# A graph network kernel: first-layer rows weighted while loading, inverse roots taken from the replicated degrees, and the stages between load and message passing reordered

## The diff under test

- The clearing of the count matrix is shared: ACT clears one half, POOL the other, and POOL then writes the diagonal, which DVE wrote before in the rounds of the load stage.
- The load stage's pipeline gets two more rounds: PE multiplies the normalised columns of each group with the first layer's weights, and ACT copies the products to an SBUF tile. The wait for the weights and the splitting of one of them move from DVE's third round to its fifth.
- The count stage has no start and windows stages of its own any more: DVE computes the windows at the head of the count stage itself. The products of message weights that the degree stage made are made there too, by PE and ACT.
- The degree stage keeps the first group only: four blocks' degrees are turned, rooted and inverted. The rest of the inverse roots is made in the first dense layer: DVE picks the degrees of 21 blocks with the identity, ACT roots them; DVE scales the stored products of a group by its column of inverse roots, in place of PE's product of that layer. The inverse roots along the free axis are made by ACT (root) and DVE (reciprocal, halves of a group) from the degrees, which every partition already holds.
- In the rounds that make the node tables, each engine's parts stand in another order, and the second bf16 part is made one round later.

```diff
-        dinv_nm = left[:, 0:BLOCKS]
-        w3_turned = left[:, P:2 * P]
-        dinv_rows = left[0:BLOCKS, 2 * P:3 * P]
+        dinv_nm = sb("dinv_nm", [P, BLOCKS])
         stats = sb("stats", [P, BLOCKS, 6])
+        w3_turned = stats[:, :, :].rearrange("p b s -> p (b s)")[:, 0:P]
+        weighted = dinv
+        degree_squares = h_fm
+        on_diagonal = shared[:, :].bitcast(U8)[:, 0:(BLOCKS - 1) * (COLS + P)].rearrange("p (b c) -> p b c", c=COLS + P)[:, :, 0:P]
...
             turn = made + (5 if gain else 3)
             return {"made": made, "from": rows_from, "gain": gain, "tables": tables, "final": final,
                     "norm": made + 2, "gained": made + 3, "turn": turn, "split": turn + 1,
-                    "last": turn + 1 if tables else turn}
+                    "last": turn + 2 if tables else turn}
...
-            rounds(nodes, *first, (nodes["norm"], shift_of), *[(nodes["gained"], gain_of)] * nodes["gain"],
-                        (nodes["turn"], add_x if nodes["final"] else copy_columns),
-                        *[(nodes["split"], left_of)] * nodes["tables"], *head)
+            rounds(nodes, (nodes["norm"], shift_of), *first, *[(nodes["gained"], gain_of)] * nodes["gain"],
+                        (nodes["turn"], add_x if nodes["final"] else copy_columns), *head,
+                        *[(nodes["split"], left_of)] * nodes["tables"])
...
+            def second_of(n, b, nb):
                 act.wait_ge(left_ready, n + 1)
                 act.activation(dst_stage[:, b:b + nb, 1, :], group(left_over[:, n % 2, 0:nb * P]), ACT.Copy).then_inc(second_parts, 1)
...
-            rounds(nodes, (nodes["norm"], normalise), *[(nodes["split"], parts_of)] * nodes["tables"], *head, (nodes["made"], root))
+            rounds(nodes, *[(nodes["split"] + 1, second_of)] * nodes["tables"], (nodes["norm"], normalise),
+                   *[(nodes["split"], parts_of)] * nodes["tables"], *head, (nodes["made"], root))
...
-            rounds(nodes, *[(nodes["gained"], shift_rows)] * nodes["gain"], *[(nodes["split"], third), (NG, clear)] * nodes["tables"], *head)
+            rounds(nodes, *[(nodes["gained"], shift_rows)] * nodes["gain"], *[(nodes["split"] + 1, third), (NG, clear)] * nodes["tables"], *head)
...
-            rounds(nodes, *[(nodes["turn"], turn)] * (not nodes["final"]), *[(nodes["split"], products)] * nodes["tables"], *head)
+            rounds(nodes, *head, *[(nodes["turn"], turn)] * (not nodes["final"]), *[(nodes["split"], products)] * nodes["tables"])
...
-        DIAG_STEPS = 4
+        CLEARED_BY_ACT = BLOCKS * COLS // 8
         rows_in = node_stages(0, x_nm)
+        rows_in["last"] = rows_in["turn"] + 2
...
-                act.activation(shared[:, :], ones[:, 0:1].to_broadcast([P, BLOCKS * COLS // 4]), ACT.Copy,
+                act.activation(shared[:, 0:CLEARED_BY_ACT], ones[:, 0:1].to_broadcast([P, CLEARED_BY_ACT]), ACT.Copy,
                                scale=0.0).then_inc(counts_cleared, 1)
-                nodes_on_act(rows_in, act)
+
+                def weighted_out(n, b, nb):
+                    act.wait_ge(products_ready, n + 1)
+                    act.activation(weighted[:, cols(b, nb)], bank[4 + n % 2][:, 0:nb * P], ACT.Copy).then_inc(weighted_ready, 1)
+
+                nodes_on_act(rows_in, act, (rows_in["turn"] + 2, weighted_out))
...
+                pool.memset(shared[:, CLEARED_BY_ACT:], 0.0).then_inc(diagonal_set, 1)
+                pool.wait_ge(diagonal_set, 1)
+                pool.wait_ge(counts_cleared, 1)
+                pool.tensor_copy(on_diagonal, ident[:, :].unsqueeze(1).to_broadcast([P, BLOCKS - 1, P]))
+                pool.tensor_copy(counts[:, BLOCKS - 1, cols(BLOCKS - 1, 1)], ident[:, :])
...
-                    if n == 2:
+                    if n == 4:
                         split_features_weights()
-                    if n == 3:
+                    if n == 5:
                         negate_bias()
-                    if n >= NG - DIAG_STEPS:
-                        step_of = n - (NG - DIAG_STEPS)
-                        diagonal(step_of * BLOCKS // DIAG_STEPS, (step_of + 1) * BLOCKS // DIAG_STEPS)
...
+                def first_products(n, b, nb):
+                    if n == 0:
+                        pe.wait_ge(loaded, 16 * WEIGHT_LOADS)
+                    pe.wait_ge(columns_ready, n + 1)
+                    if n >= 2:
+                        pe.wait_ge(weighted_ready, n - 1)
+                    for t in range(nb):
+                        last = pe.matmul(bank[4 + n % 2][:, t * P:(t + 1) * P], h_fm[:, cols(b + t, 1)], wg[:, 0, :],
+                                         start=True, stop=True)
+                    last.then_inc(products_ready, 1)
+
+                nodes_on_pe(rows_in, pe, (rows_in["turn"] + 1, first_products))
...
         def count_windows(dve, link):
-
-
-            dve.tensor_scalar(win_word[:, :], win_lo_i[:, :], 2, None, ALU.logical_shift_right)
+            link(dve.tensor_scalar(win_lo[:, :], lo_all[:, :], pass_off[:, 0:1], float(NODES), ALU.add, ALU.min))
+            link(dve.tensor_copy(win_lo_i[:, :], win_lo[:, :]))
+            dve.tensor_tensor(rel[:, :].rearrange("p (c t) -> p c t", t=TPC),
+                              dst_f[:, :].rearrange("p (c t) -> p c t", t=TPC),
+                              win_lo[:, :].unsqueeze(2).to_broadcast([P, CHUNKS, TPC]), ALU.subtract)
+            link(dve.tensor_scalar(pass_off[:, :], pass_off[:, :], float(WIN), None, ALU.add))
+            dve.tensor_scalar(win_word[:, :], win_lo_i[:, :], 2, None, ALU.logical_shift_right).then_inc(windows_ready, 1)
...
+                count_windows(dve, Chain(dve, dve_done))
...
+                pe.transpose(bank[4][:, 0:P], w3[:, :], ident[:, :]).then_inc(turned, 1)
+                pe.wait_ge(columns_ready, 1)
+                pe.matmul(bank[5][:, 0:P], w3_turned[:, :], u1b[:, :], start=True, stop=True).then_inc(products_ready, 1)
+                pe.wait_ge(columns_ready, 2)
+                pe.matmul(bank[4][:, P:P + 1], u1b[:, :], b3_col[:, :], start=True, stop=False)
+                pe.matmul(bank[4][:, P:P + 1], w3u1b[:, :], b2_col[:, :], start=False, stop=True).then_inc(products_ready, 1)
...
-        edge_passes("count", count_engines)
+        with nc.Fori(0, passes):
+            with phase("count") as block:
+                count_engines(block)
...
         with phase("degree") as block:
-
-
             @block.tensor
             def _(pe):
-                for b in range(BLOCKS):
-                    last = pe.matmul(bank[0][:, b:b + 1], deg[0:1, cols(b, 1)], ones[0:1, 0:1], start=True, stop=True)
+                b, nb = GROUPS[0]
+                for t in range(nb):
+                    last = pe.matmul(bank[0][:, t:t + 1], deg[0:1, cols(b + t, 1)], ones[0:1, 0:1], start=True, stop=True)
                 last.then_inc(columns_done, 1)
-                pe.transpose(bank[7][:, 0:P], w3[:, :], ident[:, :]).then_inc(turned, 1)
-                pe.wait_ge(inverted, 1)
-                pe.transpose(bank[6][0:BLOCKS, P:2 * P], dinv_nm[:, 0:BLOCKS], ident[:, :]).then_inc(pe_done, 1)
-                pe.wait_ge(spread, 1)
-                for n, (b, nb) in enumerate(GROUPS):
-                    for t in range(nb):
-                        last = pe.matmul(bank[n][:, t * P:(t + 1) * P], ident[0:BLOCKS, b + t:b + t + 1].to_broadcast([BLOCKS, P]),
-                                         dinv_rows[:, :], start=True, stop=True)
-                    last.then_inc(pe2_done, 1)
-                    if n == 0:
-                        pe.wait_ge(columns_ready, 1)
-                        pe.matmul(bank[7][:, 2 * P:3 * P], w3_turned[:, :], u1b[:, :], start=True, stop=True).then_inc(products_ready, 1)
-                    if n == 3:
-                        pe.wait_ge(columns_ready, 2)
-                        pe.matmul(bank[7][:, P:P + 1], u1b[:, :], b3_col[:, :], start=True, stop=False)
-                        pe.matmul(bank[7][:, P:P + 1], w3u1b[:, :], b2_col[:, :], start=False, stop=True).then_inc(products_ready, 1)
 
             @block.scalar
             def _(act):
+                b, nb = GROUPS[0]
+                act.wait_ge(columns_done, 1)
+                act.activation(dinv_nm[:, b:b + nb], bank[0][:, 0:nb], ACT.Sqrt, bias=1.0).then_inc(columns_rooted, 1)
                 convert(act, 0, True)
-                act.wait_ge(columns_done, 1)
-                act.activation(dinv_nm[:, :], bank[0][:, 0:BLOCKS], ACT.Sqrt, bias=1.0).then_inc(act_done, 1)
-                act.wait_ge(turned, 1)
-                act.activation(w3_turned[:, :], bank[7][:, 0:P], ACT.Copy).then_inc(columns_ready, 1)
-                act.wait_ge(pe_done, 1)
-                act.activation(dinv_rows[:, :], bank[6][0:BLOCKS, P:2 * P], ACT.Copy).then_inc(spread, 1)
-                for n, (b, nb) in enumerate(GROUPS):
-                    act.wait_ge(pe2_done, n + 1)
```

(128 more changed lines are left out.)

3 lines of the change are left out of this document (removed).

## What the kernel has to compute

```python
h = jnp.maximum(_layernorm(x, axis=-1), 0.0)

def gcn_layer(x, W, b, src, dst, num_nodes):          # three of them
    h = x @ W
    deg = jnp.zeros((num_nodes,), dtype=h.dtype).at[dst].add(1.0) + 1.0
    dinv = jax.lax.rsqrt(deg)
    coef = dinv[src] * dinv[dst]
    msg = h[src] * coef[:, None]
    agg = jnp.zeros_like(h).at[dst].add(msg)
    agg = agg + h * (dinv * dinv)[:, None]
    return agg + b

x = x + three_gcn_layers(h)                            # relu after the first two
h = jnp.maximum(_layernorm(x, axis=-1), 0.0)
for _ in range(3):                                     # message passing
    m_in = jnp.concatenate([h[src], h[dst], edge_attr], axis=-1)
    m = _mlp(m_in, msg_w1, msg_b1, msg_w2, msg_b2, msg_w3, msg_b3)
    agg = jax.ops.segment_sum(m, dst, num_segments=n)
    upd = _mlp(jnp.concatenate([h, agg], axis=-1), upd_w1, upd_b1, upd_w2, upd_b2, upd_w3, upd_b3)
    h = _layernorm(h + upd, ln_g, ln_b)
return x + h
```

## Baseline

| | before |
|---|---|
| time, median of 3 runs | 2373.5 us (2370.36 to 2373.94) |
| profiled execution: its time / its span | 2374.72 us / 2373.1 us |
| mean granted TensorE clock | 0.829 of full |
| PE / PEld busy | 1891.7 us (80%) / 1429.1 us (60%) |
| DVE / ACT / POOL busy | 1148.9 (48%) / 727.9 (31%) / 1388.1 us (58%) |
| load ends, count loop starts | 43.1 us, 55.7 us |
| degree stage starts; first dense product | 307.1 us; 338.4 us |
| last dense product; first work of the message steps | 673.2 us; 722.0 us |

### One profiled run, no edit

The page is one execution under the profiler, slowest core; times in us unless marked ns, Lnnn a source line. Parts: engine busy times, 40 slices in busy tenths (PEclk is TensorE's granted clock), DMA queues, the critical chain, the costliest instruction groups (busy, mean ns, idle before and its releaser), DMA issues. The chain is left out here.

```text
span 2373.1 us, 45419 instructions
## 1 busy us (share of the span) xinstructions
PE 1891.7 (80%) x11166; PEld 1429.1 (60%) x11166; DVE 1148.9 (48%) x3557; ACT 727.9 (31%) x1382; POOL 1388.1 (58%) x1436
## 2 busy tenths in 40 slices
PE   1666689999976888878885788888885888888887
PEld 1333365454554676767674667667774777777775
DVE  6999933534242344444443344444443344444443
ACT  5666634444341222222221122222221121111111
POOL 0333314434016777777773777777774777777774
PEclk9888869999986788888886788887886787778877
DMA  2000014443015545555543455555552454454442
GB/s 60 0 0 0 0 38 116 118 120 94 1 51 131 123 127 133 126 134 130 131 114 81 123 130 128 130 130 131 130 130 73 120 127 124 126 126 125 125 124 61
DMA packets 231863, 236.82 MB, mean 100 GB/s; under 512 B 77378, under 2 KB 198668, under 8 KB 231796
## 3 DMA queue, kind: packets, MB, share of 16 engines
q1 hardware_dynamic: 191860, 154.12, 24.3%
q0 software_dynamic: 39936, 81.87, 15.0%
HBM read 201.32 MB, written 34.51 MB: 99 GB/s over the span
## 5 line engine op out<-in xcount | busy, mean ns | idle before, releaser
L1575 POOL DMA_INDIRECT shared<-src_table,idx x1248 | 1184.3, 949 | 448.7 <-issue 345.2
L1624 ACT ACTIVATE shared<-bank,b_col 128x512 f32<-128x512 f32 x312 | 214.2, 686 | 869.6 <-PE bank L1715 868.1
L1715 PE MATMUL bank<-ident,shared 128*128 128x128 f32 x1248 | 288.6, 324 | 213.2 <-DMA shared<-src_table,idx 211.0
L1724 PE MATMUL bank<-w,shared 128*128 128x128 f32 x2496 | 428.8, 328 | 0.0
L1734 PEld LDWEIGHTS bank<-shared 128*128 128x128 f32 x2496 | 396.9, 241 | 29.5 <-DVE shared L1430 15.6
L1715 PEld LDWEIGHTS bank<-ident,shared 128*128 128x128 f32 x1248 | 191.0, 161 | 364.3 <-DMA shared<-src_table,idx 287.4
L1734 PE MATMUL bank<-shared 128*128 128x39 f32 x2496 | 390.3, 317 | 21.0 <-DVE shared L1450 17.0
L1724 PEld LDWEIGHTS bank<-w,shared 128*128 128x128 f32 x2496 | 391.8, 239 | 0.0
L1450 DVE TENSOR_TENSOR shared<-bank,b_neg 128x512 f32<-128x512 f32 x312 | 215.4, 690 | 250.7 <-PE bank L1724 248.4
L1708 PE MATMUL bank<-shared,w1c_pair 96*128 96x512 bf16 x624 | 222.7, 443 | 40.9 <-DMA shared<-edge_table 40.9
L1413 DVE COPY idx<-src_sb 128x4 int32 (+1 forms) x312 | 63.0, 205 | 378.2 <-PE bank L1715 346.5
(11 more groups left out here) (208 smaller groups left out, 2057.2 us busy)
## 6 DMA issues: line engine op xcount, KB each, us to landing
shared<-edge_table SPq DMA_DIRECT2D x312, 192.0 KB
shared<-dst_short SPq DMA_DIRECT2D x312, 117.0 KB
shared<-src_table,idx POOLq DMA_INDIRECT x1248
edge_table<-x_nm SPq DMA_DIRECT2D x104, 128.0 KB, 2.4
shared<-dst_table SPq DMA_DIRECT2D x312, 29.2 KB
x_nm<-in_edge_q SPq DMA_DIRECT2D x13, 512.0 KB, 3.6
edge_table<-x_nm SPq DMA_DIRECT2D x104, 64.0 KB, 1.9
dst_table<-shared SPq DMA_DIRECT2D x47, 96.0 KB
```

Of the source, the lines that this page charges most:

```text
L1575: pool.indirect_dma_start(out=rows[:, j, :], out_offset=None, in_=src_old, in_offset=bass.IndirectOffsetOnAxis(ap=idx[:, j:j + 1].bitcast( ...
L1624: act.activation(r1[:, k % 2, :], z[k % 2][:, :], ACT.Relu, bias=b1_col[:, 0:1]).then_inc(relu1_done, 1)
L1715: ins = pe.matmul(z[k % 2][:, t * P:(t + 1) * P], rows[:, k * TPC + t, :], ident[:, :], start=False, stop=(t == TPC - 1), is_transpose=True)
L1724: ins = pe.matmul(y[k % 2][:, t * P:(t + 1) * P], r1[:, k % 2, t * P:(t + 1) * P], w2[:, :], start=True, stop=True)
```

## Measured

Change in run time: -0.75%.

The kernel takes 2355.4 us (median of 8 runs, 2345.28 to 2360.08) against 2370.6 us (8 runs, 2365.94 to 2373.94): ratio 0.9925, 95% interval 0.9906 to 0.9944. It is faster: the medians lie 15.2 us apart, and the ratio makes it 0.75% or about 18 us, at most half of the 35.5 us forecast. The profiled execution took 2352.8 us, its span is 2351.2 us, 21.9 us less than the span before.

What follows compares the result with a forecast made beforehand. Bound by chains across engines and stage boundaries, then by PE in the dense layers. Savings of 23 + 6 + 2.5 + 3 + 4 less 3 us of stalls gave 35.5 us: 2338 us forecast, range 2325 to 2352.

Steps and rivals of the forecast that it cites:

- The degree stage: From the degree stage's start to the first dense product: fewer one-column matmuls and a shorter chain, 23 us less of 31.3.
- Stage boundaries: Before and after the windows: two stage boundaries with a memset go, 1.6 us of idle time each, 3 us saved.
- The table rounds: Rounds that make the node tables: bound by serial waits, so reordering each engine's parts saves 4 us.
- The first dense layer: Layer one: six products of rows go, 6 us of PE time saved; PE stalls behind DVE's pick cost 3 us.
- the rival to the slower side: Layer one: DVE late by 1.6 us for every block, 25 blocks cost 40 us, kernel 2378 us; slower: chance 0.02.
- The load stage: Load stage: halved ACT clearing starts rounds early; the wait for weights and two more rounds take back most; 2.5 us saved.

## Afterwards

### Why the prediction was half right and missed its range

The main cause: the kernel became faster because the degree stage no longer makes all inverse roots between barriers (31.3 us before and 7.2 after, from its start to the first dense product), and it gained at most half of the 35.5 us forecast because the load stage grew by 12.9 us where it was to shrink by 2.5. The first half of this is read from the two traces; the second was also tested, by undoing its two causes.

- **The degree stage: right.** The prediction said that 50 one-column matmuls and the spreading of the roots make up a serial chain, and that 23 us go. From the stage's start to the first dense product it took 31.3 us before and 7.2 after: 24.1 us less.
- **Stage boundaries: right.** 3 us were forecast for the two stages that vanish ahead of the count loop; 2.9 us went.
- **The table rounds: right.** 4 us were forecast from the reordering of serial waits; the stretch from the last dense product to the message steps fell from 49.0 to 44.3 us. No run undid the reordering alone, so only the size is confirmed.
- **The first dense layer: right in kind, mis-sized.** The prediction took off 6 us of products and put 3 us on stalls behind DVE's new work, 3 us less in all. The trace shows 5.0 us for the products (the next product started 0.95 us after a full group's) and 4.9 us of stalls, and the layer, from its first product to the first rows of the next, took 104.48 us instead of 105.33: 0.9 us less. DVE's reciprocal took 6.8 ns a column, just under the estimate of 7 to 13, DVE was not late for every block, and the rival to the slower side did not come about.
- **Luck in the dense layers.** The whole stretch of dense layers fell by 8.4 us, and 7.5 of them passed at the two changes from one layer to the next, where the change alters no instruction (14.5 and 13.8 us before, 10.4 each after). There DVE scales columns by the inverse roots, with two inputs from SBUF. Before, POOL's splitting of features fell on that time, some of these operations took 2.0 to 2.6 us, and PE ran slower behind them; after, POOL was waiting for a load and they took 0.7. With ACT's clearing put back alone, POOL's work fell there again, and the two changes of layer took 16.8 and 15.0 us. This is read from the traces and no run tested it. So the profiled execution of the kernel as changed had a good alignment, which hides part of the miss in its span.
- **The load stage: the step that failed.** The prediction said that halving ACT's clearing lets the rounds start early, that the wait for the weights and the two new rounds take most of it back, and that 2.5 us stay. The stage took 12.9 us more. Two things were left out.
  - First, what POOL's half does to DVE. With POOL clearing 10,138 words in 8.54 us, DVE's first cast took 9.34 us instead of 0.84, the next one 2.95 instead of 0.41, and the statistics of the first group began 11 us later, at 25.7 instead of 14.6 us. With the clearing given back to ACT alone, the cast took 0.38 us, PE's first turn came 6.3 us earlier and the stage ended 9.4 us earlier. The Trainium skill, page "SBUF — State Buffer", section "Who interferes with whom", says that a copy or cast on the vector engine in a two-port mode and a GpSimd instruction exclude each other, the later one being blocked entirely; the 9.34 us, which end 0.24 us after POOL's clearing, agree. Which mode the cast ran in no row shows, but its 0.38 us for 416 columns are short against the 0.59 us of a two-input operation on as many. The same section says that an operation with two SBUF inputs contends with a GpSimd instruction that reads SBUF: under POOL's cast such an operation took 1.04 us instead of 0.16, and a one-input reciprocal its usual 0.18, which agrees too. It says that the ports the two share are held for the whole instruction; with POOL's clearing cut into eight instructions back to back the cast still took 8.99 us, so here the measured hold is longer than one instruction.
  - Second, where the added products stand. PE multiplied a group before it turned the next one, so a round was copy, products, turn in series: 3.7 us a round with products of 2.08 us, and 4.9 us in a round where the products waited for ACT's copy of earlier ones. With the turn put ahead of the products a round took 2.2 us, and the stage ended 8.3 us earlier although DVE still started late. Part of this is PE's own pace: its products took 1.13 us there. With the old order kept and ACT's clearing put back, they took 1.16 us in the last rounds and a round 2.4 us, so at the faster pace the order matters little, and what sets the pace was not tested. The prediction counted added rounds, not the order on PE within them.
  - Together the two account for the stage: with both undone it ended 14.7 us earlier. Of the two single runs, the one with the clearing put back gained 6.3 us by the start and 3.1 us by PE's faster pace in the last rounds; the second part is not DVE's. With both undone the kernel took 2338.9 us and the load stage 41.3 us. The forecast had been 2338 us, with a load stage of 40.6 us; so the other terms came out near the forecast in sum, and the load stage is the miss, as far as runs that spread over 15 us can show.
- **What the range left out.** The prediction gave the load stage a net gain of 2.5 us and no risk. Its strongest rival was placed on DVE in the first dense layer, where all stalls came to 4.9 us, and not in the stage where POOL got new work beside DVE.

### What to carry to other kernels

Moving a long clearing to an idle POOL is not free: look at what DVE does in those microseconds, above all at casts, copies and operations with two SBUF inputs, and count their delay as the whole length of POOL's unbroken row of clearings. When a stage of a software pipeline is added, write down each engine's order within a round and follow the chain through it: on the traces here, work added ahead of the step that others wait for sets the round's pace, the same work behind it can be hidden. And a sum of savings should carry a risk in every stage where an engine gets new work, not only in the one where most of it goes. A difference in a stretch that was not touched deserves a look too: here 7.5 us came from where POOL's work happened to fall.

### What the runs showed of the hardware that I had not expected

- A row of eight POOL clearings without gaps (8.80 us in all) held a DVE cast as long as one clearing of 8.54 us did: 8.99 against 9.34 us, and every held cast ended about 0.24 us after POOL's last clearing. Cutting the clearing did not let DVE in. Between POOL's two casts of the diagonal, though, DVE's cast did get in: it ended at 17.62 us, while POOL's second cast ran from 17.30 to 17.78 us and took 0.48 us instead of the 0.29 it took with DVE's cast out of the way.
- The same turns and products of a full group took 1.06 and 2.08 us in some rounds and 0.60 to 0.66 and 1.13 to 1.16 us in others, in the old order as in the new one. The granted clock did not tell them apart: it read 0.50 in one kernel and 1.00 in another with the same 2.08 us.
- DVE operations with two inputs from SBUF, 512 columns each, took 0.7 us alone and up to 2.6 us beside POOL's subtraction of 1,024 columns. Where they met, a change from one dense layer to the next took 13.8 to 16.8 us, and 10.4 us where they did not, so that kernels with the same instructions took 326.2 to 337.8 us in the layers; the message steps took 1649.2 to 1656.2 us. A gain of 10 us ahead of them is seen in the trace more surely than in a few times.
